# Attention and a mixture of experts on one core: the first unit's row maxima taken during the projection, the choice of experts moved into attention

**Profile.** How to read it: one execution, slowest core, us unless ns; L and a number is a source line. 1 busy time by engine, 2 the same in 40 slices (tenths; PEclk the granted TensorE clock), 3 DMA queues, 4 the chain that set the end, 5 groups by cost and what they waited for, 6 DMA issues and landing times. The chain is left out here.

```text
span 1480.3 us, 34033 instructions
## 1 busy us (share of the span) xinstructions
PE 1381.1 (93%) x12848; PEld 927.3 (63%) x12848; DVE 1091.5 (74%) x2582; ACT 903.6 (61%) x1299; POOL 443.3 (30%) x367
## 2 busy tenths in 40 slices
PE   5886999999999989999999997699999999999987
PEld 4672444444444434444444433699999999999986
DVE  6658999889999989999999930365656656656544
ACT  5540277767777767777777775355555555555544
POOL 5503148777634234352000001022222222222222
PEclk9995599999999999999999998899999999999989
DMA  5774534553276755564124002955555556556577
GB/s 200 236 262 86 172 113 64 102 106 97 55 135 158 205 176 156 184 151 53 27 30 53 6 10 45 372 147 156 158 144 161 153 150 162 146 159 155 146 190 255
DMA packets 202831, 204.88 MB, mean 138 GB/s; under 512 B 83902, under 2 KB 174576, under 8 KB 201522
## 3 DMA queue, kind: packets, MB, share of 16 engines
q1 hardware_dynamic: 174866, 131.40, 36.0%
q0 software_dynamic: 27808, 71.32, 16.2%
HBM read 133.89 MB, written 68.77 MB: 137 GB/s over the span
## 5 line engine op out<-in xcount | busy, mean ns | idle before, releaser
L967 ACT ACTIVATE probs<-sc 128x1024 f32<-128x1024 f32 x512 | 523.0, 1025 | 207.0 <-PE sc L882 151.8
L1000 DVE CUSTOM_DVE_ANT_0 biased<-sm,bias_qk 128x512 bf16<-128x512 f32 x576 | 374.0, 689 | 25.8 <-PE sm L839 18.4
L1150 PE MATMUL gu<-w_all,x_hi 128*128 x1136 | 291.9, 330 | 1.8 <-DVE x_lo L1253 1.1
L866 PE MATMUL sc<-stack 64*128 64x512 f32 x1024 | 258.1, 500 | 4.0 <-DMA stack<-maxT 4.0
L839 PE MATMUL sm<-stack 62*128 62x512 f32 x1024 | 250.9, 455 | 10.5 <-DVE rowmax L1003 7.5
L1003 DVE TENSOR_REDUCE rowmax<-sm 128x1 f32<-128x512 f32 x384 | 247.4, 686 | 8.8 <-remote 2.1
L1126 POOL DMA_INDIRECT sum_dram<-ys,row_of x71 | 109.5, 1542 | 401.6 <-ACT ys L1226 380.8
L866 PEld LDWEIGHTS sc<-stack 64*128 64x128 f32 x1024 | 95.9, 184 | 212.4 <-issue 189.3
L1150 PEld LDWEIGHTS gu<-w_all,x_hi 128*128 128x128 f32 x1136 | 201.9, 190 | 2.5 <-issue 2.5
L1266 DVE TENSOR_TENSOR h_lo<-ht,h_hi 128x384 fp32r<-128x384 f32 x142 | 72.6, 553 | 157.0 <-ACT h_hi L1219 157.0
L1150 PE MATMUL gu<-w_all,x_lo 128*128 x568 | 184.1, 324 | 0.0
(11 more groups left out here) (176 smaller groups left out, 1867.5 us busy)
## 6 DMA issues: line engine op xcount, KB each, us to landing
wd_raw<-w_dn_in SPq DMA_DIRECT2D x142, 384.0 KB, 3.6
stack<-qk_dram SPq DMA_DIRECT2D x192, 128.0 KB
qk_dram<-w_gu SPq DMA_DIRECT2D x32, 512.0 KB, 5.0
w_raw<-w_gu_in POOLq DMA_DIRECT2D x8, 1408.0 KB, 6.9
w_split<-w_all POOLq DMA_DIRECT2D x4, 2816.0 KB, 12.6
w_all<-w_split POOLq DMA_DIRECT2D x4, 2816.0 KB, 24.9
xs_dram<-w_gu POOLq DMA_DIRECT2D x18, 512.0 KB, 3.2
xs<-xs_dram SPq DMA_DIRECT2D x71, 128.0 KB, 3.1
```

What stands on the lines that cost most here:

```text
L866: last = nc.tensor.matmul(sc[:, 2 * hp + s, :], stacks[buf][rows, 1, hp, P * i:P * i + P], stacks[buf][rows, 0, hp, HALF * half:HALF * hal ...
L967: nc.scalar.activation(probs[:, step % 2, 2 * hp:2 * hp + 2, :], sc[:, 2 * hp:2 * hp + 2, :], ACT.Exp, scale=1.0 / SCALE_INV).then_inc(sem ...
L1000: nc.vector.tensor_tensor_reduce(biased[:, slot], sm[:, slot, :], table, 1.0, LOWEST, ALU.add, ALU.max, to).then_inc(sem["ring_free"], 1)
L1150: last = nc.tensor.matmul(gu[:, 2 * j + which, 0:IC], x[:, k, :], w_all[:, bass.ds(e * (2 * GK) + at, IC)], start=(i == 0), stop=(i == 3 * ...
```

**Old kernel.**

| what | before |
|---|---|
| median of 3 runs | 1479.34 us (1477.42 to 1484.76) |
| the profiled execution's own time | 1482.23 us |
| its span in the trace | 1480.3 us |
| PE busy | 1381.1 us (93%) |
| DVE busy | 1091.5 us (74%) |
| ACT busy | 903.6 us (61%) |
| POOL busy | 443.3 us (30%) |
| POOL idle before it loads the split weights back (line 1119), waiting for the experts' block | 243.8 us |

**Task.**

```python
def reference(x, ...):                       # x: (4, 1024, 256) fp32
    xn = _layernorm(x)
    # attention: 16 heads of 16, softmax over 1024 keys in each of 4 sequences
    Q, K, V = (heads(xn @ W.T + b) for W, b in ((Wq, bq), (Wk, bk), (Wv, bv)))
    scores = einsum('bhqd,bhkd->bhqk', Q, K) / sqrt(16)
    scores = scores + sigmoid(et_gate) * time_bias[clip(k - q + 62, 0, 124)] + is_gate
    context = softmax(scores) @ V            # (4, 16, 1024, 16)
    context = context.transpose(0, 2, 1, 3, 4).reshape(4, 1024, 256)   # rank 4: heads end up along rows
    attn = context @ Wo.T + bo
    # experts: 8, hidden 704, the 2 best of each token, softmax weights of the two, normalised
    topw, topi = top_k(softmax(xn @ w_router.T), 2)
    ffn = sum_k topw_k * down_k(silu(gate_k(xn)) * up_k(xn))
    return x + attn + ffn
```

**Change tried.** Three things are moved. First, the 64 maxima of unit 0 and the first 12 of unit 1 are computed inside the projection, from the second half of chunk 3 on: TensorE sends a few products after each tile into two PSUM banks of their own, and VectorE takes them between its other work; transposes and query and key tiles now share four banks (`pairs`), a pair for each chunk in turn. The loads of the first two units' operands move to earlier places in SyncE's queue. Second, the block that chooses the experts is gone: VectorE finds the two best logits of one 128-token tile in each step of attention's units 0 and 1, and the rest of the choice is done by GpSimd, with one product and one copy in unit 2. The weights of the two experts come from the difference of their logits. Third, ScalarE copies the values out of PSUM without their bias; the value bias goes through the output weights once, and a row for each head is added to the output bias in DRAM, which GpSimd then adds to x as before, in four parts instead of three.

```diff
 LEAD = 3
+EARLY = MAXIMA + 4 * LEAD
+COUNT_UNIT, COUNT_STEP = 2, 8
...
-        stacks = mem["stacks"]
+        stacks, rowmax, negmax, maxT = (mem[n] for n in ("stacks", "rowmax", "negmax", "maxT"))
+
+        def qk(c, m):
+            return pairs[:, 2 * (c % 2) + m % 2, :]
+
+        def tr(c):
+            return pairs[:, 2 * (c % 2):2 * (c % 2) + 2, :]
 
         @block.sync
...
+                    if m == 0 and c == 2:
+                        for b in range(PSLOTS):
+                            sp.wait_ge(sem["parts_stored"][b], 16 * uses(b, 2 * 4))
+                        sp.wait_ge(sem["rows_set"], 4)
+                        load_stacks(mem, sem, sp, 0)
+                    if m == 0 and c == 4:
+                        sp.wait_ge(sem["rows_set"], 8)
...
-                    for b in range(PSLOTS):
-                        sp.wait_ge(sem["parts_stored"][b], 16 * uses(b, 2 * 4))
...
             tables = bias_tables(mem)
             store(NC - 2, tables)
             store(NC - 1)
...
                 act.wait_ge(sem["tr_ready"], c + 1)
-                nc.scalar.activation(xhi[:, c % 2], tr[:], ACT.Copy).then_inc(sem["xhi_ready"], 1)
-
-            def logits(c, a):
+                nc.scalar.activation(xhi[:, c % 2], tr(c), ACT.Copy).then_inc(sem["xhi_ready"], 1)
+
+            def values(c, a):
+
                 n = 4 * c + a
-                act.wait_ge(sem["v_taken"], n + 1)
+                act.wait_ge(sem["vr_ready"], n + 1)
+                v, at = value_row(mem, n)
+                nc.scalar.activation(v[:, at:at + VROW].rearrange("p (h w) -> p h w", h=H)[:, :, 0:HD],
+                                     vr[:, a % 2, 0:D].rearrange("p (h d) -> p h d", h=H), ACT.Copy)
                 nc.scalar.activation(mem["logits"][:, n, :], vr[:, a % 2, D:D + E], ACT.Copy)\
...
+            maxed = [0]
+
+            def early_maxima(count):
+
+                for k in range(maxed[0], min(maxed[0] + count, EARLY)):
+                    u, n = k // MAXIMA, k % MAXIMA
+                    if k == 0:
+                        dve.wait_ge(sem["bias_spread"], 16 * 6)
+                    dve.wait_ge(sem["early_scores"], k + 1)
+                    take_max(nc, mem, u, n, early[:, k % 2, :], biased[:, k % 2]).then_inc(sem["early_taken"], 1)
+                    if n == MAXIMA - 1:
+                        dve.wait_ge(sem["early_taken"], k + 1)
+                        take_negmax(nc, mem, u).then_inc(sem["negmax_ready"], 1)
+                maxed[0] = min(maxed[0] + count, EARLY)
...
-            def values(c, a):
-                n = 4 * c + a
-                dve.wait_ge(sem["vr_ready"], n + 1)
-                v, at = value_row(mem, n)
-                nc.vector.tensor_tensor(v[:, at:at + VROW].rearrange("p (h w) -> p h w", h=H)[:, :, 0:HD],
-                                        vr[:, a % 2, 0:D].rearrange("p (h d) -> p h d", h=H),
-                                        bv[:].rearrange("p (h d) -> p h d", h=H), ALU.add)\
-                    .then_inc(sem["v_taken"], 1)
-
             def chunk(c):
+                maxima = early_maxima if c > 3 else lambda count: None
                 take_lo(c, 0)
+                maxima(2)
                 if c + 2 < NC:
                     raw_stats(c + 2)
+                maxima(1)
                 take_lo(c, 1)
                 if c + 1 < NC:
                     x_lo(c + 1)
+                maxima(1)
                 if c + 2 < NC:
                     statistics(c + 2)
+                maxima = early_maxima if c > 2 else maxima
+                maxima(1)
                 take_lo(c, 2)
-                values(c, 0)
+                maxima(2)
                 take_lo(c, 3)
-                for a in range(1, 4):
-                    values(c, a)
+                maxima(2)
                 if c + 2 < NC:
                     invert(c + 2)
+                maxima(5)
...
+            early_maxima(max(MAXIMA - maxed[0], 0))
+            early_maxima(4)
+            dve.wait_ge(sem["maxT_hi"], 1)
+            nc.vector.tensor_tensor(maxT[:, 1, :], pairs[0:HU * QT, 0, 0:P], maxT[:, 0, :], ALU.subtract)\
+                .then_inc(sem["maxT_lo"], 1)
+            dve.wait_ge(sem["bo_product"], 1)
+            dve.wait_ge(sem["biases"], 16 * (2 + P // HD))
+            nc.vector.tensor_tensor(bo, vr[0:H, 0, 0:D], bo, ALU.add).then_inc(sem["bo_ready"], 1)
+            early_maxima(EARLY)
...
+                if c > 1:
+                    pe.wait_ge(sem["lo_ready"], 4 * (c - 1))
...
-                    if c:
-                        pe.wait_ge(sem["lo_ready"], 4 * c + m - 3)
+                    if m >= 2:
+                        pe.wait_ge(sem["lo_ready"], 4 * c + m - 1)
                     i = 0
                     for k in range(KT):
                         for w, x in ((wqk_hi, xhi), (wqk_hi, xlo), (wqk_lo, xhi)):
...
                     last.then_inc(sem["qk_ready"], 1)
+                    if c > 3 or c == 3 and m >= 2:
+                        early_products((2, 1, 2, 2)[m])
                     if m == 1 and c + 1 < NC:
                         x_T(c + 1)
+                        if c > 3:
+                            early_products(1)
...
+                    if c > 2:
+                        early_products((1, 1, 2, 2)[a])
+
+            def early_products(count):
+                for k in range(sent[0], min(sent[0] + count, EARLY)):
+                    if k % MAXIMA == 0:
+                        pe.wait_ge(sem["stack_loaded"][k // MAXIMA], 16 * LOADS)
+                    if k >= 2:
+                        pe.wait_ge(sem["early_taken"], k - 1)
+                    max_product(nc, mem, k // MAXIMA, k % MAXIMA, early[:, k % 2, :]).then_inc(sem["early_scores"], 1)
+                sent[0] = min(sent[0] + count, EARLY)
 
             x_T(0)
             pe.wait_ge(sem["w_lo"], 1)
             for c in range(NC):
                 chunk(c)
+            early_products(max(MAXIMA - sent[0], 0))
+            early_products(4)
+
+            pe.wait_ge(sem["biases"], 16 * (2 + P // HD))
+            pe.wait_ge(sem["logits_taken"], NT - 1)
+            for k in range(KT):
+                last = nc.tensor.matmul(vr[0:H, 0, 0:D], bv[:], wo[:, k, :], start=(k == 0), stop=(k == KT - 1))
+            last.then_inc(sem["bo_product"], 1)
+            pe.wait_ge(sem["negmax_ready"], 1)
+            pe.wait_ge(sem["lo_ready"], 4 * (NC - 1))
+            nc.tensor.transpose(pairs[0:HU * QT, 0, 0:P], negmax[:], mem["ident"][:]).then_inc(sem["maxT_done"], 1)
+            early_products(EARLY)
+
+
+def max_near(j, half):
+
+    at = T - P - P * j + HALF * half - BQ_FROM
+    return at < BQ_NEAR + BQ_W and at + HALF > BQ_NEAR
+
+
+def max_product(nc, mem, u, n, bank):
+
+    hp, j, half, s = n // (4 * QT), n // 4 % QT, n // 2 % 2, n % 2
+    rows, stack = slice(64 * s, 64 * s + ROW_MAX), mem["stacks"][u % NBUF]
+    return nc.tensor.matmul(bank, stack[rows, 0, hp, P * j:P * j + P], stack[rows, 1, hp, HALF * half:HALF * half + HALF],
+                            start=True, stop=True, skip_group_check=True)
+
+
+def take_max(nc, mem, u, n, bank, biased):
+    hp, j, half, s = n // (4 * QT), n // 4 % QT, n // 2 % 2, n % 2
+    to = mem["rowmax"][:, u % 2, s, hp, j, half:half + 1]
+    if not max_near(j, half):
+        return nc.vector.tensor_reduce(to, bank, AX.X, ALU.max)
+    at = T - P - P * j + HALF * half - BQ_FROM
+    table = mem["bias_qk"][:, at:at + HALF] if j else mem["bias_q0"][:]
+    return nc.vector.tensor_tensor_reduce(biased, bank, table, 1.0, LOWEST, ALU.add, ALU.max, to)
+
+
+def take_negmax(nc, mem, u):
+    return nc.vector.tensor_reduce(mem["negmax"][:], mem["rowmax"][:, u % 2].rearrange("p s h j f -> p (s h j) f"),
+                                   AX.X, ALU.max, negate=True)
+
+
+def load_max_rows(mem, sem, queue, u):
+    buf = u % NBUF
+    queue.wait_ge(sem["maxT_lo"], u + 1)
+    for s in range(2):
...
-def phase_route(nc, io, mem, sem):
...
-        @block.vector
...
-            for t in range(NT):
-                last = nc.vector.max(best[:, t], ex[:, t])
...
-            for t in range(NT):
-                last = nc.vector.max_index(besti[:, t], best[:, t], ex[:, t])
...
+def route(nc, mem, sem, pool):
+
+
+    link, _ = linker(pool, sem["route_chain"])
+    eng = nc.gpsimd
+    best, picked, away, rest = (mem[n] for n in ("r_best", "r_picked", "r_away", "r_rest"))
+    pool.wait_ge(sem["picked"], NT)
+    eng.tensor_tensor(rest[:, 0], best[:, :, 1], best[:, :, 0], ALU.subtract).then_inc(sem["ex_ready"], 1)
+    link(eng.tensor_copy(picked, mem["r_index"][:, :, 0:TOPK]))
+    for k in range(TOPK):
+        own = mem["onehot"][:, k]
+        link(eng.tensor_tensor(away, picked[:, :, k:k + 1].to_broadcast([P, NT, E]),
+                               mem["iota8"][:].unsqueeze(1).to_broadcast([P, NT, E]), ALU.subtract))
+        link(eng.tensor_tensor(away, away, away, ALU.mult))
+        link(eng.tensor_scalar(away, away, 1.0, -1.0, ALU.min, ALU.mult))
```

(129 more changed lines are left out.)

101 lines of the change are left out of this document (48 added, 53 removed).

**Predicted.** VectorE was taken to bound the start. A first step 22 us earlier, less 8 us given back in the steps of units 0 and 1, made -14 us: 1465 us, between 1448 and 1477 us.

**Effect.** New time over old: 0.9912, so faster.

| | kernel before | changed kernel |
|---|---|---|
| median, 8 runs each | 1480.55 us | 1469.38 us |
| ratio to the kernel before | 1 | 0.9912, 95% interval 0.9890 to 0.9935 |
| profiled execution: its time, its span | 1482.23, 1480.3 us | 1467.52, 1465.5 us |
| attention's first product of scores | 172.12 us | 149.19 us |
| first product of scores to the start of the last eviction of the context | 740.4 us | 750.1 us |

The changed kernel is 0.9% faster. Its first step of attention comes 22.9 us earlier, attention then lasts 9.7 us longer, and the rest is 1.6 us shorter: 14.8 us between the two profiled executions, 11.2 us between the medians. The end of attention is taken here as the start of the last eviction of the context, at 912.5 us before and 899.3 us after.

The account below looks back on a forecast made before the run.

Parts of the forecast that it names:

- Where the first step would begin: Start of attention: projection ends near 140 us, about 10 us follow, first step at 150 us, 22 us earlier.
- VectorE becomes the limit of the projection: Projection from chunk 3 on: VectorE has some 78 us of work, with handoffs some 85 us.
- The choice inside the steps costs 8 us: Attention's units 0 and 1: 32 steps get a MAX8 and a FIND_INDEX8, some 0.3 us a step, mostly lengthening it.
- GpSimd's later start costs nothing, since it idles 243.8 us before the experts: GpSimd's scatters start some 60 us later, which its 243.8 us of idle time before the experts takes up.
- The sum: Whole kernel: -22 us at the first step and +8 us in the steps make -14 us; the experts are untouched.

**Why the prediction was right in the sum and wrong in some of its terms.**

The prediction forecast 1465 us, 14 us less than before; the median moved by 11.2 us, from 1480.55 to 1469.38 us.

**The main cause.** Attention's first step begins at 149.19 us instead of 172.12 us, 22.9 us earlier, and about half of that is given back inside attention (9.7 us in the profiled pair, 11.7 us between 22.9 us and the 11.2 us of the medians). The lead comes from both moves. With the early maxima alone undone the first step began at 159.47 us. So the early maxima bring 10.3 us when the choice is already inside attention, and moving the choice brings 12.6 us when the maxima stand where they stood before. With the block of the choice alone put back the first step began at 164.09 us, which gives 14.9 us for the block and 8.0 us for the maxima. In that execution, though, the same projection ended 3.6 us later than in the changed kernel, with the granted clock at 0.50 from 66 to 76 us; without these 3.6 us the block comes to 11.3 us and the maxima to 11.6 us. Each move is thus worth 10 to 13 us at the first step.

**Where the first step would begin: right.** The prediction took 15 us for the block and 47 us for the maxima off the front, added 55 us of VectorE work to a projection with 3.5 us of idle VectorE in a chunk of 11 us, let the projection end near 140 us and came to 150 us. The last query and key product was at 130.19 us instead of 104.74 us, the last such eviction on VectorE at 132.27 us, the last product of the values at 135.8 us, and the first step at 149.19 us.

**VectorE becomes the limit of the projection: not shown.** The prediction counted only what the maxima cost VectorE and put the cost of their products on TensorE at nothing, though TensorE was busy 8.80 of 10 us there before. Between the starts of two chunks TensorE was busy 10.04 of 11.31 us before and 16.54 of 17.70 us in the changed kernel, 6.5 us more for 14 early products, some 0.46 us each; VectorE went from 7.54 to 14.94 us. So TensorE had 1.2 us of free time in such a chunk and VectorE 2.8 us. From 52 to 137 us VectorE was busy 67.1 of 85 us, where the prediction counted 78 us, and TensorE 79.7 us. With the values given back to VectorE chunk 4 took 19.5 instead of 17.7 us, near the 1.7 us that four copies cost, but at a lower granted clock as well. With 32 products of TensorE left out the first step came later, at 157.19 us, with the clock at 0.50 over much of the projection. Which of the two engines ends a chunk at the full clock stays open.

**The choice inside the steps costs 8 us: right in kind, too large.** The prediction reckoned 0.3 us for each of 32 pairs of MAX8 and FIND_INDEX8. ScalarE evicts the context once in half a unit (eight steps), and the distance of these evictions grew from 23.6 and 22.3 us to 24.4 and 23.0 us. Against the kernel with the block put back the first four half units, which hold the pairs, took 1.2, 0.8, 0.7 and 0.9 us longer, 3.6 us in all or 0.11 us a pair, and the first half of unit 2, where counts are made and copied, 1.0 us longer: 4.6 us together. A pair does take 0.30 us from the start of MAX8 to the end of FIND_INDEX8 (201.16 to 201.46 us), but the next reduction starts before that end, at 201.38 us, so the pair costs VectorE 0.22 us; the rest of the difference to 0.11 us was found in idle time. With the two best found twice these half units grew by another 4.8 us, 0.15 us for each further pair, which confirms that most of what VectorE gets in addition comes through.

**GpSimd's later start costs nothing, since it idles 243.8 us before the experts: wrong.** GpSimd's work is off the critical path, but its transfers share the DMA engines with four small transfers that are on it, the rows of a unit's maxima, issued some 5 us before TensorE needs them. The changed kernel waited 11.3 us for those rows, the kernel before 4.0 us, and after the long waits the granted clock fell. With one wait added to the kernel before, which starts GpSimd's clearing of the memory for the scattered tokens, its first transfer of this part, at 292 instead of 133 us and changes nothing else, the waits rose to 15.2 us and the time from 1480.94 to 1486.33 us, a ratio of 1.0035 (1.0009 to 1.0060). In these three traces every wait of more than 0.1 us for the rows fell where a transfer of GpSimd was under way (the clearing, the scatter, or a load or store of x or of weights). The kernel before had one long one, 3.3 us at 549 us, beside a store of split weights.

Two more kernels that moved GpSimd's start lost time in attention too. With the maxima late (first clearing transfer at 275.65 us) the first step came 12.6 us earlier and the kernel was 4.8 us slower than before. With the block put back (171.67 us) it came 8.0 us earlier and the kernel was no faster (1.0009, 0.9991 to 1.0027). Each of the two moves alone thus brought nothing, and only both together outweighed the loss. The loss does not follow how late GpSimd starts. Reckoned from the median times and the first steps of the profiled executions, and less 4.6 us where the choice is in the steps, it is 8.7 us for a start 39 us later, 7.1 us in the changed kernel (133 us later), 12.8 us with the maxima late (143 us later), and 5.4 us with the added wait alone (159 us later). So the later start is shown to be a cause, and it is not shown to be all of the loss in the kernels that change more than it.

The Trainium skill says in "DMA: Bandwidth & Descriptors", section "Queues, rings and completion order", that each DMA engine takes turns between the queues it has work for, a packet at a time. The traces fit it, but do not show the turns themselves. In the changed kernel the four row transfers were being issued for 4.79 us at 712 us, beside GpSimd's store of split weights, and for 2.41 or 2.42 us at eight of the 16 units. Why the kernel before meets fewer of these collisions than the later ones is open, and whether the four-part staging of x adds to it was not tried.

**The sum.** 22.9 us of lead, less 4.6 us for the choice in the steps, less what the starts of units give back, is 11.2 us by the medians, so about 7 us fall to the starts of units and what goes with them. In the profiled pair they are 5.1 of 9.7 us, and 1.6 us come back behind attention. The two errors, 3.4 us too much for the choice and nothing for GpSimd, went against each other. That the total came out near is luck to that extent; the first step, the largest term, was forecast within 1 us.

**What to carry to other kernels.**

Moving an engine that is off the critical path to a later time is a change of its own: its transfers meet other moments of the path. So look for small transfers with little slack beside it, and test it alone with a single added wait. Work hidden in an earlier stage is worth its time there minus what that stage grows by, and every engine that the work needs has to be counted: here 76 maxima that took 47 us by themselves brought 8 to 12 us at the first step, and each of them cost TensorE some 0.46 us besides VectorE's 0.69 us. 32 pairs of small VectorE operations put into steps with VectorE at 93% cost 3.6 us. Measure halves of a change together and apart: here each half alone brought nothing, and both brought 11 us. And before the distance of two traces is put down to an edit, look at the stages that the edit leaves alone: one projection here was 3.6 us longer than the same code in another execution.

**What was not expected of the hardware.**

Taking work from TensorE did not shorten the projection. In the one run with 32 products of 128x512 left out of chunks 4 to 7 the granted clock was 0.50 from 105 to 120 us, where the changed kernel held 1.00, and a chunk took 21.5 us instead of 17.7 us. That the missing products let the clock fall is not shown: it stood at 0.72 from 60 to 70 us already, before the first of them was left out, and with all products in place another kernel had 0.50 from 66 to 76 us. And a wait of 2 to 4 us of TensorE at the start of a unit could cost more than itself: after 2.16 us of waiting at 387 us the clock stood at 0.74 and 0.91 in two windows of 5 us around it, and the half unit took 3.6 us longer.
